# Two expert layers: results stored in block order, gathered where they are combined

## The chip, the core and the metric

The kernel runs on one core of one Trainium2 chip. A core has five engines that run beside each other and meet at semaphores: TensorE (PE in the profile; PEld is its weight load), VectorE (DVE), ScalarE (ACT), GpSimd (POOL) and SyncE (SP). Transfers between the chip's memory and the on-chip buffers are issued by an engine's queue and carried by 16 DMA engines. The metric is the device time of one launch in microseconds, as the median of several runs.

## The reference

A stack of four gated layers works on `x` of 32 x 64 tokens with 128 features. Each layer adds a gated attention over a context and a gated feed-forward part. In layers 1, 2 and 3 the feed-forward part is a mixture of eight experts, of which each token uses two. For layer 2, cut to what matters:

```python
probs = jax.nn.softmax(xf @ w_router, axis=-1)
topk_w, topk_idx = jax.lax.top_k(probs, TOP_K)          # TOP_K = 2
weights = sum of topk_w over the chosen experts
h = jax.nn.gelu(einsum('te,ieh->tih', xf, w1) + b1)     # 8 experts, 128 -> 512
out = einsum('tih,ihe->tie', h, w2) + b2                # 512 -> 128
out = sum(out * weights[..., None], axis=1)
x = x + jnp.tanh(g_ffn[2]) * out
```

Layer 1 has the same form without biases and with another weighting of the two experts. In layer 3 the gate has 128 outputs, so a token's two choices may lie outside the eight experts; in layers 1 and 2 each token has exactly two.

## The kernel before

All 2048 tokens lie in `m.x`, 128 to a tile, 16 tiles. The program is a row of stages, each a block of five instruction streams, with a barrier between stages. For an expert layer the stages are `router` (normalizes the tokens, writes them to the DRAM tensor `XN`, finds the two best experts), `dispatch` (sorts the 4096 pairs of token and expert into blocks of 128 that belong to one expert), `mlp` (the expert loop over these blocks) and `combine`.

`dispatch` runs on VectorE. For each pair it works out its place, `m.desti` (block times 128 plus slot), and from that, by small matmuls of one-hot tiles, for each slot of each block the token (`m.tok`) and the row of the result tensor `YS` that it belongs to (`m.goal`). A slot without a pair gets a spare row.

`mlp` has a step for each block, written once for each engine and software-pipelined: step b of TensorE does the result matmuls of block b (L1343), the hidden matmuls of block b+2 (L1351) and the transpose of block b+3's tokens (L1357). GpSimd in step b gathers the tokens of block b+4 from `XN` with an indirect transfer (L1250; a copy by VectorE, L1265, puts its indices in `idx_t`) and scatters the results of block b to `YS` with a second one (L1254; its indices come from a copy too, L1285). VectorE also copies the weights of the block's expert, whose number it loads into a register (L1268): first weights L1271, with biases L1274 in layers 2 and 3, second weights L1278, the second bias L1281; then it moves the result out of PSUM to `ys` (L1288, or L1291 with a bias). In its stream L1274 waits for the activations of block b+1, and the second weights of block b+1 come behind it. ScalarE copies the turned tokens (L1312) and does the activation (L1331, or four of L1323 with biases). `xg` and `ys` have two buffers each. The first blocks up to 1 are written out; all others run in a hardware loop of two blocks a turn, whose number of turns is loaded from `m.nbi`:

```python
            for b in range(-4, 2):
                step(b, b % 2)
            with eng.Fori(2, blocks, 2) as i:
                step(i, 0)
                step(i + 1, 1)
```

`combine` loads `YS`, in which row k * 2048 + token holds the token's k-th result, with four plain transfers (L1371) and adds both results to `x` with their weights (L1388), eight tiles at a time; then come the statistics of the next normalization (L1394, `row_stats`), whose power -0.5 is taken on GpSimd (`row_powers`, L127), and a few matmuls on TensorE that compute nothing (`warm_up`, L95).

Of the kernel before, what the change touches and what calls it, by code (L numbers as in the profile page):

```python
# [10 lines left out]
ACT, ALU = mybir.ActivationFunctionType, mybir.AluOpType  # L11
# [4 lines left out]
P = 128  # L16
# [17 lines left out]
GATHER_NUMBERS = range(210, 228)  # L34
# [1019 lines left out]
def dispatch(nc, m, layer, tg):  # L1054
# [3 lines left out]
    with sems(nc, f"d{layer}_", "chain", "marks_ready", "sums_done", "gap_ready", "exp_done", "hot_ready", "list_step") as s, nc.Block() as block:  # L1058
        @block.vector
        def _(dve):  # L1060
# [23 lines left out]
            nc.vector.tensor_reduce(m.valid[:, 0, :], by_tile(m.hot[0]), AX_X, ALU.add)  # L1084
            valid_done = mark(nc.vector.tensor_reduce(m.valid[:, 1, :], by_tile(m.hot[1]), AX_X, ALU.add))
# [39 lines left out]
            after(valid_done)  # L1125
            after(weights_done)
            nc.vector.tensor_tensor(m.wt[:], m.wt[:], m.valid[:], ALU.mult)
            token_done = mark(nc.vector.tensor_tensor(m.named[:], m.valid[:], m.con["token"].unsqueeze(1).to_broadcast([P, 2, T]), ALU.mult))
# [23 lines left out]
            after(token_done)  # L1152
            after(slot_done)
            for g in range(J // G):
# [8 lines left out]
                nc.vector.tensor_tensor(m.hot_blk[q][:], m.hot_f[q][:], over(m.named, NBX), ALU.mult).then_inc(s.hot_ready, 1)  # L1163
# [12 lines left out]
            both_done = mark(nc.vector.tensor_tensor(both, first, m.PT1[:, 0:NBX], ALU.add))  # L1176
# [3 lines left out]
            after(both_done)  # L1180
            where_done = mark(nc.vector.scalar_tensor_tensor(where, both, 0.5, m.con["spare"], ALU.is_lt, ALU.mult))
            first_done = mark(nc.vector.tensor_scalar(first, both, 1.0, 1.0, ALU.max, ALU.subtract))
            after(first_done)
            nc.vector.tensor_copy(m.tok[:], first)
            where_done = mark(nc.vector.tensor_tensor(where, where, first, ALU.add))
            both_done = mark(nc.vector.tensor_scalar(both, m.PT1[:, 0:NBX], 0.5, float(N), ALU.is_gt, ALU.mult))
            after(both_done)
            nc.vector.tensor_tensor(m.goal[:], where, both, ALU.add)
# [8 lines left out]
        def _(pe):  # L1197
# [5 lines left out]
            for g in range(J // G):  # L1203
                bank = (m.PT0, m.PT1)[g * G // T]
                pe.wait_ge(s.hot_ready, g + 1)
                for j in range(G):
                    out = nc.tensor.matmul(bank[:, 0:NBX], m.hot_slot[g % 2][:, j, :], m.hot_blk[g % 2][:, j, :],
                                           start=g * G % T + j == 0, stop=g * G % T + j == T - 1)
                out.then_inc(s.list_step, 1)
# [5 lines left out]
def mlp(nc, m, layer, W, b1=None, b2=None):  # L1215

# [8 lines left out]

    hT, z, ez = [pr[:, 0:F] for pr in m.probs], [pr[:, F:2 * F] for pr in m.probs], [m.PTs[:, i * F:(i + 1) * F] for i in range(2)]  # L1230
    with sems(nc, f"m{layer}_", *names) as s, nc.Block() as block:
        def run(eng, step):
            blocks = eng.value_load(m.nbi[0:1, 0:1], min_val=4, max_val=NB)
            for b in range(-4, 2):
                step(b, b % 2)
            with eng.Fori(2, blocks, 2) as i:
                step(i, 0)
                step(i + 1, 1)

        @block.sync  # L1240
        def _(sp):
            blocks = sp.value_load(m.nbi[0:1, 0:1], min_val=4, max_val=NB)
            settle(sp, (y_out[0], blocks * 8), (y_out[1], blocks * 8))

        @block.gpsimd
        def _(pool):
            def step(b, p):
                u, q = b + 4, p
                settle(pool, (s.idx_ready, u + 1), (s.xT_done, u - 1))
                nc.gpsimd.indirect_dma_start(m.xg[q][:], None, m.XN, bass.IndirectOffsetOnAxis(ap=m.idx_t[q][:], axis=0))\  # L1250
                    .then_inc(xg_in[q], 16)
                if live(b):
# [3 lines left out]
            pool.wait_ge(m.zeros_out, 16)  # L1256
# [3 lines left out]
        def _(dve):  # L1260
            def step(b, p):
                u, q = b + 4, p
                if not isinstance(u, int) or u >= 2:
                    arrived(dve, xg_in, u - 2, q)
                nc.vector.tensor_copy(m.idx_t[q][:], m.tok[:, tile_of(u)]).then_inc(s.idx_ready, 1)  # L1265
# [16 lines left out]
                if live(b):  # L1282
                    if not isinstance(b, int) or b >= 2:
                        arrived(dve, y_out, b - 2, p)
                    nc.vector.tensor_copy(m.goal_t[p][:], m.goal[:, tile_of(b)])  # L1285
                    upto(dve, s.y_done, b)
                    if b2 is None:
                        nc.vector.tensor_copy(m.ys[p][:], Y[p][:, 0:D]).then_inc(s.y_ready, 1)  # L1288
                    else:
                        upto(dve, s.b2_ready, b)  # L1290
                        nc.vector.scalar_tensor_tensor(m.ys[p][:], Y[p][:, 0:D], SELU_SCALE if selu else 1.0,  # L1291
# [44 lines left out]
        def _(pe):  # L1336
            def step(b, p):
# [16 lines left out]
                if live(u):  # L1354
                    arrived(pe, xg_in, u, q)
                    upto(pe, s.xgT_ready, u - 1)
                    nc.tensor.transpose(m.bankA[:, 0:P], m.xg[q][:], m.ident).then_inc(s.xT_done, 1)  # L1357
# [59 lines left out]

W_NAMES = ["q0", "k0", "v0", "o0", "q1", "k1", "v1", "o1", "g2", "v2", "o2", "q2", "k2", "q3", "k3", "v3", "o3"]
# [22 lines left out]
def program(nc, a, out):  # L1441
    with ExitStack() as c:
        def sb(name, shape, dt=F32):
# [4 lines left out]
        m.gather_sems = {(layer, n): [c.enter_context(nc.semaphore(f"{n}{layer}_{i}", num=next(numbers))) for i in range(2)]  # L1448
                       for layer in (1, 2, 3) for n in ("xg_in", "y_out")}
# [270 lines left out]
```

## Time and profile before

| | us |
|---|---|
| median of 3 runs | 912.36 (912.18 to 912.4) |
| the profiled execution | 911.26 |
| its span | 909.6 |
| TensorE busy | 596.9 (66%) |
| VectorE busy | 549.4 (60%) |
| GpSimd busy | 366.3 (40%) |
| ScalarE busy | 348.1 (38%) |
| L1250, 92 gathers on GpSimd | 91.2 busy |
| L1254, 80 scatters on GpSimd | 81.9 busy |

The rows further down come from one profiled execution. Times are microseconds from the start of its span. In a row of the time line the first number is the start, the second the time taken, then engine, line, operation, what it writes and reads, and how many instructions were merged (`x8`); in brackets is how long the engine stood idle before and what released it. "issue" is idle time for which the profile shows no release. A busy time of TensorE is modelled from its pipelined matmuls.

### The profile page before, as it was taken

The page shows a single profiled execution, that of the slowest core. Times are in us where ns is not written, and L with a number is a line of the kernel's source. Part 1 is how long each engine was busy: PE and PEld are TensorE (multiplying, and loading weights), DVE is VectorE, ACT ScalarE, POOL GpSimd, SP SyncE. Part 2 cuts the span into 40 slices and gives each one's busy share as a digit, 9 for nine tenths or more (in the row PEclk, how much of TensorE's full clock was granted, in tenths as well). Part 3 has the DMA queues.
Part 4 walks back from the last instruction along what each step waited for, and adds up shares of the span by engine and source line. Part 5 has one row for each costly group of instructions (what it writes and reads, how often), then busy time and mean ns, then how long its engine had stood idle before and what let it go on. Part 6 is the DMA issues. An engine that isn't in the chain of part 4 may idle for free. (4 is left out here: it accounts for less than half of the span.)

```text
span 909.6 us, 17290 instructions
## 1 busy us (share of the span) xinstructions
PE 596.9 (66%) x5363; PEld 458.5 (50%) x5363; DVE 549.4 (60%) x1789; ACT 348.1 (38%) x892; POOL 366.3 (40%) x404
## 2 busy tenths in 40 slices
PE   0799831389988177884299517888429997872550
PEld 0476620156766167773178516777306765451450
DVE  4399958636763944442646584565365776488454
ACT  0677536145651023232041104455305674550350
POOL 3388730255530067774100005777426642000340
PEclk9899955579995579998578558999858998886695
DMA  6000007440001011112330101111230000100115
GB/s 191 1 2 2 2 0 287 136 170 3 1 1 48 0 39 49 50 51 45 102 162 1 46 1 36 51 49 50 37 90 1 3 1 1 35 12 1 22 31 144
DMA packets 37244, 44.53 MB, mean 49 GB/s; under 512 B 4992, under 2 KB 29568, under 8 KB 36416
## 3 DMA queue, kind: packets, MB, share of 16 engines
q1 hardware_dynamic: 30816, 31.38, 10.8%
q0 software_dynamic: 5504, 11.28, 5.0%
q10 hardware_dynamic: 864, 1.10, 0.3%
q8 instruction: 34, 0.56, 0.3%
q14 instruction: 26, 0.21, 0.1%
HBM read 32.21 MB, written 11.53 MB: 48 GB/s over the span
## 5 line engine op out<-in xcount | busy, mean ns | idle before, releaser
L1250 POOL DMA_INDIRECT xg<-XN,idx_t x92 | 91.2, 991 | 196.0 <-DVE idx_t L1265 160.8
L255 POOL TENSOR_TENSOR kexp<-kT,consts 128x1024 f32<-128x1024 f32 x48 | 91.1, 1898 | 86.2 <-ACT qT L344 86.0
L1343 PE MATMUL PT<-w,probs 128*128 128x128 f32 x640 | 90.4, 285 | 23.2 <-issue 10.1
L1351 PE MATMUL S<-xgT,w 128*128 128x128 f32 x688 | 98.3, 289 | 2.1 <-ACT xgT L1312 2.1
L1343 PEld LDWEIGHTS PT<-w,probs 128*128 128x128 f32 x640 | 79.3, 195 | 31.1 <-issue 24.1
L1254 POOL DMA_INDIRECT YS<-ys,goal_t x80 | 81.9, 1023 | 29.8 <-issue 20.0
L1351 PEld LDWEIGHTS S<-xgT,w 128*128 128x128 f32 x688 | 90.1, 204 | 4.2 <-ACT xgT L1312 4.2
L173 DVE TENSOR_REDUCE rowmax<-S 128x16 f32<-128x1024 f32 x48 | 58.7, 1223 | 48.3 <-PE S L397 48.1
L1312 ACT COPY xgT<-bankA 128x128 f32<-128x128 f32 x89 | 23.7, 266 | 152.8 <-PE bankA L1357 152.8
L127 POOL TENSOR_TENSOR rstd<-x_base,minus_half 128x8 f32<-128x8 f32 (+1 forms) x12 | 17.7, 1477 | 148.9 <-DVE x_base L118 148.9
L95 PE MATMUL S<-wts,consts 128*128 128x512 f32 x30 | 25.1, 997 | 74.4 <-DVE x L1388 49.9
L412 PEld LDWEIGHTS PT<-consts,probs 128*128 128x128 f32 x384 | 42.1, 143 | 44.6 <-ACT probs L335 23.5
L455 PE MATMUL PT<-vexp,PTs 128*64 128x18 f32 x1536 | 55.3, 215 | 9.0 <-ACT PTs L305 6.6
L455 PEld LDWEIGHTS PT<-vexp,PTs 128*64 128x64 f32 x1536 | 52.8, 143 | 16.8 <-issue 16.8
L412 PE MATMUL PT<-consts,probs 128*128 128x128 f32 x384 | 53.9, 285 | 6.6 <-ACT probs L335 5.5
L335 ACT ACTIVATE probs<-probs 128x1024 f32<-128x1024 f32 x48 | 50.8, 1058 | 18.7 <-DVE probs L189 9.2
L1357 PE MATMUL bankA<-consts,xg 128*128 128x128 f32 x89 | 28.8, 323 | 44.3 <-DMA xg<-XN,idx_t 42.4
L1323 ACT ACTIVATE probs<-S,b 128x128 f32<-128x128 f32 x192 | 55.0, 374 | 0.0
L397 PE MATMUL S<-kexp,qT 64*64 64x512 f32 x384 | 54.7, 641 | 0.0
L305 ACT COPY PTs<-PT 128x1024 f32<-128x1024 f32 x32 | 32.4, 1013 | 50.2 <-issue 40.3
L95 PEld LDWEIGHTS S<-wts,consts 128*128 128x128 f32 x30 | 8.7, 314 | 84.3 <-DVE x L1388 50.3
L1271 DVE COPY w<-WA 128x512 f32 x50 | 22.0, 441 | 36.8 <-issue 20.2
(300 smaller groups left out, 1319.1 us busy)
## 6 DMA issues: line engine op xcount, KB each, us to landing
WA<-in_moe SPq DMA_DIRECT2D x1, 4096.0 KB, 14.5
WB<-in_moe SPq DMA_DIRECT2D x16, 256.0 KB, 5.9
WA<-in_moe SPq DMA_DIRECT2D x4, 1024.0 KB, 7.7
probs<-YS SPq DMA_DIRECT2D x6, 512.0 KB, 5.3
kexp<-YS SPq DMA_DIRECT2D x6, 512.0 KB, 6.3
YS<-xg SPq DMA_DIRECT2D x1, 2048.0 KB, 22.3
XN<-probs SPq DMA_DIRECT2D x6, 256.0 KB, 2.4
XN<-kexp SPq DMA_DIRECT2D x6, 256.0 KB, 2.3
```

What stands on the lines that cost most here:

```text
L95: nc.tensor.matmul(m.S[0][:, 0:F], m.ident, m.wts[:, 0:4, :].rearrange("p a b -> p (a b)"), start=True, stop=True)
L173: nc.vector.tensor_reduce(mx(u)[:], sc, AX_X, ALU.max).then_inc(s.max_done, 1)
L255: nc.gpsimd.tensor_tensor(m.kexp[u % 2][:], m.kT[u % 2][:].unsqueeze(1).to_broadcast([P, HALF, P]), m.head_mask.unsqueeze(2).to_broadcast( ...
L335: nc.scalar.activation(pr, pr, ACT.Exp, scale=scale).then_inc(s.exp_done, 1)
L397: out = nc.tensor.matmul(m.S[q][rows, h * F:(h + 1) * F], m.qT[q][half, rows], m.kexp[q][half, :, rows], start=not L1, stop=True)
L412: out = nc.tensor.transpose(m.PT[:, cc * P:(cc + 1) * P], m.probs[t % 2][:, cc * P:(cc + 1) * P], m.ident)
L455: out = nc.tensor.matmul(m.PT[64 * b:64 * b + 64, cc * VW:(cc + 1) * VW], turned, m.vexp[t % 4][:, b, cc * VW:(cc + 1) * VW], start=True, ...
L1250: nc.gpsimd.indirect_dma_start(m.xg[q][:], None, m.XN, bass.IndirectOffsetOnAxis(ap=m.idx_t[q][:], axis=0))\
L1254: nc.gpsimd.indirect_dma_start(m.YS, bass.IndirectOffsetOnAxis(ap=m.goal_t[p][:], axis=0), m.ys[p][:], None)\
L1323: out = nc.scalar.activation((z if selu else hT)[q][:, k * P:(k + 1) * P], H_[q][:, k * P:(k + 1) * P], ACT.Identity if selu else func[lay ...
L1343: out = nc.tensor.matmul(Y[p][:, 0:D], hT[p][:, k * P:(k + 1) * P], m.w2[p][:, k * D:(k + 1) * D], start=(k == 0), stop=(k == FC - 1))
L1351: out = nc.tensor.matmul(H_[q][:, k * P:(k + 1) * P], m.w1[q][:, k * P:(k + 1) * P], m.xgT[q][:], start=True, stop=True)
```

## The change

In layers 1 and 2 a result block is stored as it comes, block b to rows 128 b and on of a new DRAM tensor `YB`, by a plain transfer that SyncE issues. GpSimd issues only the gathers of tokens. The combining stage of these layers, `combine_by_gathers`, fetches for each tile and each of the two choices the 128 result rows by an indirect transfer with `m.desti` as index, 32 in all, into four pairs of buffers (in `m.ctx`, which is free by then), and adds each pair to `x` as it lands. Layer 3 keeps the old way.

With it come: the first 28 blocks of the loop are written out, and only those from 28 on run in the hardware loop; in the written-out part the gathers take their indices straight from `m.tok`, run five blocks ahead, and `xg` and `ys` have four buffers; `dispatch` leaves out what is not needed any more in layers 1 and 2 (`valid`, `named`, `goal`); the blocks of `YB` that may stay unwritten are zeroed once; `row_powers` runs on four groups of four tiles in place of two of eight.

```diff
@@ dispatch, vector
-            nc.vector.tensor_reduce(m.valid[:, 0, :], by_tile(m.hot[0]), AX_X, ALU.add)
-            valid_done = mark(nc.vector.tensor_reduce(m.valid[:, 1, :], by_tile(m.hot[1]), AX_X, ALU.add))
+            if layer == 3:
+                nc.vector.tensor_reduce(m.valid[:, 0, :], by_tile(m.hot[0]), AX_X, ALU.add)
+                valid_done = mark(nc.vector.tensor_reduce(m.valid[:, 1, :], by_tile(m.hot[1]), AX_X, ALU.add))
...
-            after(valid_done)
             after(weights_done)
-            nc.vector.tensor_tensor(m.wt[:], m.wt[:], m.valid[:], ALU.mult)
-            token_done = mark(nc.vector.tensor_tensor(m.named[:], m.valid[:], m.con["token"].unsqueeze(1).to_broadcast([P, 2, T]), ALU.mult))
+            if layer == 3:
...
-            both_done = mark(nc.vector.tensor_tensor(both, first, m.PT1[:, 0:NBX], ALU.add))
+            if layer == 3:
+                both_done = mark(nc.vector.tensor_tensor(both, first, m.PT1[:, 0:NBX], ALU.add))
...
+            if layer != 3:
+                nc.vector.tensor_scalar(m.tok[:], first, 1.0, 1.0, ALU.max, ALU.subtract)
+            else:
...
@@ mlp
+    in_order = not selu
+    written_out = PAIRS // P - 4 if in_order else 0
+    by_list = written_out + 4 if in_order else 0
+    ahead = 5 if in_order else 4
...
-            for b in range(-4, 2):
+            for b in range(-ahead, max(written_out, 2)):
                 step(b, b % 2)
-            with eng.Fori(2, blocks, 2) as i:
+            with eng.Fori(max(written_out, 2), blocks, 2) as i:
...
@@ mlp, sync
+                    settle(sp, (s.y_ready, b + 1))
+                    sp.dma_start(m.YB[rows, :], m.ys[place(b, p)][:]).then_inc(y_out[place(b, p)], 16)
...
@@ mlp, gpsimd
+                if in_order and isinstance(b, int):
+                    u = b + ahead
+                    if u < by_list:
+                        upto(pool, s.xT_done, u - 4 if u < written_out + 2 else u - 2)
+                        gather(u, u % 2, m.tok[:, u:u + 1])
+                else:
+                    u = b + 4
+                    settle(pool, (s.idx_ready, u + 1 - by_list), (s.xT_done, u - 1))
+                    gather(u, p, m.idx_t[p][:])
-                if live(b):
+                if live(b) and not in_order:
                     settle(pool, (s.y_ready, b + 1))
                     nc.gpsimd.indirect_dma_start(m.YS, bass.IndirectOffsetOnAxis(ap=m.goal_t[p][:], axis=0), m.ys[p][:], None)\
                         .then_inc(y_out[p], 16)
...
+def combine_by_gathers(nc, m, layer):
+
+    GROUPS = 4
...
+        @block.gpsimd
+        def _(pool):
+            for t in range(T):
+                upto(pool, s.joined, t - 4)
+                for k in range(2):
+                    nc.gpsimd.indirect_dma_start(m.yk[t % 4][k], None, m.YB, bass.IndirectOffsetOnAxis(ap=m.desti[:, k, t:t + 1], axis=0))\
+                        .then_inc(y_in[t % 4], 16)
+            row_powers(nc, pool, s, m, GROUPS)
...
+        @block.vector
+        def _(dve):
+            for t in range(T):
+                xt = m.x[:, t, :]
+                dve.wait_ge(y_in[t % 4], (t // 4 + 1) * 32)
+                nc.vector.scalar_tensor_tensor(xt, m.yk[t % 4][0], m.wt[:, 0, t:t + 1], xt, ALU.mult, ALU.add).then_inc(s.half_added, 1)
+                upto(dve, s.half_added, t)
+                nc.vector.scalar_tensor_tensor(xt, m.yk[t % 4][1], m.wt[:, 1, t:t + 1], xt, ALU.mult, ALU.add).then_inc(s.joined, 1)
+                upto(dve, s.joined, t)
+                last = nc.vector.bn_stats(m.bn6[:, t, :], xt)
+                if t % GROUPS == GROUPS - 1:
+                    last.then_inc(s.bn_done, 1)
+                    row_stats(nc, dve, s, m.work, m.bn6, slice(t + 1 - GROUPS, t + 1), t // GROUPS)
+            row_offsets(nc, dve, s, m, GROUPS)
...
+        @block.tensor
+        def _(pe):
+            upto(pe, s.joined, T - 1)
+            warm_up(nc, m, 3 if layer == 1 else 2)
...
+            sp.dma_start(m.YB[PAIRS:(NB + 1) * P, :].rearrange("(b p) d -> p b d", p=P),
+                         m.xg[0][:].unsqueeze(1).to_broadcast([P, E + 1, D])).then_inc(m.zeros_out, 16)
```

On GpSimd the loop of layer 1 and what follows it stood so before (the words name what is written and read; `xg` are gathered tokens, `ys` results, `ISA` and the register rows set up the loop; the part between the branch to L1236 and the comparison is one turn, two blocks):

```order
L1250 DMA xg<-XN,idx_t 128x128 x5
L1254 DMA YS<-ys,goal_t 10240x128
L1250 DMA xg<-XN,idx_t 128x128
L1254 DMA YS<-ys,goal_t 10240x128
L1236 UNCONDITIONAL_BRANCH
L1236 ISA
L1250 DMA xg<-XN,idx_t 128x128
L53 REGISTER_ALU
L1254 DMA YS<-ys,goal_t 10240x128
```

And now:

```order
L1286 DMA xg<-XN,tok 128x128 x32
L1254 UNCONDITIONAL_BRANCH
L1254 ISA
L1286 DMA xg<-XN,idx_t 128x128
L53 ISA
L1286 DMA xg<-XN,idx_t 128x128
L1254 REGISTER_ALU
L1254 COMPARE_AND_BRANCH
L1249 UNCONDITIONAL_BRANCH
L1478 UNCONDITIONAL_BRANCH
L1483 DMA ctx<-YB,desti 128x128 x32
L127 TENSOR_TENSOR rstd<-x_base,minus_half 128x4 x4
```

The scatters are gone from the loop, 32 gathers of tokens stand in a row ahead of it, and behind the barrier stand the 32 gathers of results with the four powers behind them.

On VectorE a block of layer 1 in the loop stood so before (`eb` is the table of experts, `w` the copied weights):

```order
L1265 ISA
L1265 COPY idx_t<-tok 128x1
L1268 ISA
L1268 TENSOR_LOAD eb
L1268 ISA x2
L1271 ISA
L1271 COPY w<-WA 128x512
L1278 ISA
L1278 COPY w<-WA 128x512
L61 ISA
L1285 ISA
L1285 COPY goal_t<-goal 128x1
```

A written-out block now:

```order
L1317 TENSOR_LOAD eb
L1317 ISA x2
L1320 ISA
L1320 COPY w<-WA 128x512
L1327 ISA
L1327 COPY w<-WA 128x512
L1342 COPY ys<-PT 128x128
```

The two index copies are gone and nothing stands between the second weights and the move of the result.

On SyncE, which before only waited in this stage, now stand the stores:

```order
L1251 TENSOR_LOAD nbi
L1251 ISA x2
L1269 DMA YB<-ys 128x128 x28
L1254 UNCONDITIONAL_BRANCH
L1254 ISA
L1269 ISA
L1269 DMA YB<-ys 128x128
L1266 ISA
L1269 ISA
L1269 DMA YB<-ys 128x128
```

28 of them are written out, the others stand in the loop, two a turn.

## Rows read from the trace of the kernel before

**Rows 1.** Stretches: length, busy us of PE, PEld, DVE, ACT, POOL; granted clock; DMA.

```profile
329.20:420.90 91.70, 75.25 (x601) 68.59 (x599) 43.49 (x176) 26.79 (x70) 70.37 (x71) 1.00 0.19 50
420.90:429.20 8.30, 0.33 (x1) 0.14 (x1) 0.00 (x0) 0.77 (x2) 1.53 (x2) 0.66 0.10 18
429.20:451.80 22.60, 4.91 (x6) 1.85 (x6) 13.81 (x61) 1.49 (x2) 3.34 (x2) 0.52 0.37 93
...
649.30:657.70 8.40, 0.33 (x1) 0.14 (x1) 0.01 (x1) 1.31 (x5) 1.63 (x2) 0.67 0.11 21
657.70:680.10 22.40, 3.78 (x4) 1.17 (x4) 13.81 (x61) 1.49 (x2) 3.34 (x2) 0.51 0.37 94
```

**Rows 2.** Groups of GpSimd in 329.2 to 420.9: busy us, mean ns | idle before.

```profile
L1254 POOL DMA_INDIRECT YS<-ys,goal_t x35 | 35.8, 1022 | 10.7 <-issue 9.4 <-PE bankA L1357 1.2
L1250 POOL DMA_INDIRECT xg<-XN,idx_t x36 | 35.6, 990 | 12.4 <-issue 6.4 <-DVE ys L1288 4.3 <-PE bankA L1357 1.7
```

**Rows 3.** Time line of layer 1's loop: TensorE early and later, VectorE's last result.

```profile
328.75 1.06 PE L1351 MATMUL S<-xgT,w 128*128 128x128 f32 x8
329.65 0.27 PE L1357 MATMUL bankA<-consts,xg 128*128 128x128 f32 x1
329.75 1.06 PE L1343 MATMUL PT<-w,probs 128*128 128x128 f32 x8
330.65 0.61 PE L1351 MATMUL S<-xgT,w 128*128 128x128 f32 x4
...
376.57 1.06 PE L1343 MATMUL PT<-w,probs 128*128 128x128 f32 x8
...
379.32 0.93 PE L1343 MATMUL PT<-w,probs 128*128 128x128 f32 x6 [0.56 <-issue]
...
420.58 0.28 DVE L1288 COPY ys<-PT 128x128 f32<-128x128 f32 x1
```

**Rows 4.** Time line of layer 2's loop: its second block, its last result.

```profile
555.97 1.15 ACT L1323 ACTIVATE probs<-S,b 128x128 f32<-128x128 f32 x4
555.98 1.13 PE L1343 MATMUL PT<-w,probs 128*128 128x128 f32 x8 [0.21 <-DVE w L1278]
...
557.27 0.20 DVE L1274 COPY b<-b_all 128x4 f32 x1 [0.31 <-ACT probs L1323]
557.48 0.43 DVE L1278 COPY w<-WB 128x512 f32 x1
...
558.14 0.37 PE L1343 MATMUL PT<-w,probs 128*128 128x128 f32 x1
...
649.03 0.28 DVE L1291 SCALAR_TENSOR_TENSOR ys<-PT,b_row 128x128 f32<-128x128 f32 x1
```

**Rows 5.** GpSimd's drains at the loops' ends (ns min/median/max); layer 1's last scatter.

```profile
L1231 POOLq DRAIN  x3: 3209/7473/7523, 421.5 to 887.6; - x3
...
421.75 0.99 POOL L1254 DMA_INDIRECT YS<-ys,goal_t  x1 [0.30 <-issue]
```

**Rows 6.** Time line of VectorE, the first and the last of dispatch's tail.

```profile
315.89 0.21 DVE L1173 COPY ebc<-PT 128x48 f32<-128x48 f32 x1
...
317.23 0.21 DVE L1188 TENSOR_TENSOR goal<-ebc 128x48 int32<-128x48 f32 x1
```

**Rows 7.** Time line of GpSimd, the first two gathers of layer 1, ahead of the loop.

```profile
319.29 1.21 POOL L1250 DMA_INDIRECT xg<-XN,idx_t  x1 [36.93 <-DVE idx_t L1265]
...
320.81 0.97 POOL L1250 DMA_INDIRECT xg<-XN,idx_t  x1 [0.30 <-issue]
```

**Rows 8.** Transfers issued from 300 to 480 us: count, median us to landing.

```profile
xg<-XN,idx_t POOLq DMA_INDIRECT x40, 2.6
YS<-ys,goal_t POOLq DMA_INDIRECT x36, 2.3
```

**Rows 9.** A power of four tiles (450 to 520 us); time line of layer 1's combining stage.

```profile
L127 POOL TENSOR_TENSOR rstd<-x_base,minus_half 128x4 f32<-128x4 f32 x4 | 4.0, 1007 | 52.7 <-DVE x_base L118 52.7
...
446.65 4.91 PE L95 MATMUL S<-wts,consts 128*128 128x512 f32 x6 [24.95 <-DVE x L1388]
```

## What I predict, and why

> **What bounds the kernel now.** I read the table of stretches first, cut at the barriers of layers 1 and 2 [rows 1]. Layer 1's expert loop is the 91.7 us stretch in which TensorE's granted clock is 1.00 (the upper level, 2.4 GHz). TensorE is busy for 75.25 us of it and GpSimd for 70.37 us, so busy time alone names no bound. Two GpSimd rows do [rows 2]: 36 gathers of 990 ns and 35 scatters of 1022 ns, and ahead of most of them an idle 0.30 us that nothing releases. Together (0.99 + 0.30) + (1.02 + 0.30) = 2.61 us a block, and 91.7 us over 35 blocks is 2.62. GpSimd has no free moment: it is the loop's bound.
>
> TensorE alone would be faster. In one undisturbed stretch [rows 3] the hidden matmuls (L1351) take 0.90 us from start to start, the transpose (L1357) 0.10, the result matmuls (L1343) 0.90: 1.90 us a block. At the turn of the hardware loop it is slower: from 376.57 to 379.32, 2.75 us, of which 0.56 stands under "issue", so a pair costs 1.90 + 2.75 = 4.65.
>
> Layer 2 has its biases, and there another chain shows in its first blocks, before GpSimd is full [rows 4]: four activations (555.97, 1.15 us), the bias copy at 557.27, which waits for them, the copy of the second weights at 557.48, which stands behind it on VectorE, and the result matmuls at 558.14. From one block's result matmuls to the next, 555.98 to 558.14, is 2.16 us.
>
> Behind the loop come 8.3 and 8.4 us in which nearly nothing is busy, then the combining stage with 22.6 and 22.4 us [rows 1]. The wait is GpSimd's own drain: 7.47 and 7.52 us in layers 1 and 2, 3.21 in layer 3 (the line counts three) [rows 5]. The last scatter runs from 421.75 to 422.74 and the drain began at 421.5, so it lasts 6.3 us past the scatter.
>
> **The change part by part**, for layer 1 and layer 2.
>
> *Dispatch.* The tail from L1173 to L1188 starts its 11 small operations between 315.89 and 317.23 [rows 6], 0.13 us each; six go, 0.8 us. Two more go in the middle, 0.2. The two reductions stand beside a TensorE sum that VectorE waits for anyway, and cost nothing; if that cover were gone they would give 0.7 more. **-1.0 and -1.0.**
>
> *First gather.* It waits for an index copy today. Reading its index from `tok`, it starts perhaps 0.3 us sooner (an estimate, between 0 and 0.6; the gather at 319.29 in [rows 7] stands idle until that copy). **-0.3 and -0.3.**
>
> *Loop.* GpSimd keeps one gather a block, 0.99 + 0.30 = 1.29 us, and is no longer the bound; four buffers let a gather start four transposes ahead, about 7.6 us, against 2.6 us to its landing [rows 8]. The store goes to SyncE's queue. Queued behind its waits there is nothing until the loop's end; the nearest row for its landing is today's scatter, 2.3 us [rows 8], and a buffer is wanted again four blocks later. What is late next is TensorE in layer 1 and the bias chain in layer 2. The first 28 blocks are now unrolled, so the loop turn is paid only in the last 8 (layer 1 runs 36 blocks, one scatter each [rows 8]; layer 2 too, by the page's 80 scatters less layer 3's 8). Layer 1, from block 1's result matmuls to the last VectorE result: today 329.75 to 420.86, 91.1 us [rows 3]. After: 26 blocks of 1.90 (49.4), four pairs of 4.65 (18.6), 1.5 for the last matmuls and copy: 69.5. **-21.6.** Layer 2: today 555.98 to 649.31, 93.3 us [rows 4]. After: 26 blocks of 2.2 (57.2), eight of 2.4 (19.2; the chain plus part of the loop turn, an estimate), 2.4 at the end: 78.8. **-14.5.** Bounds: 1.9 to 2.6 us a block in each, the latter today's.
>
> *End of the loop.* No scatter is left, and GpSimd's last gather is issued about a block before the end. No row says what the drain counts. If it goes with the number of indirect transfers (76 for 6.3 us, layer 3's 20 for about 2.0 if its last scatter takes the same 1.2 of the drain), 40 gathers leave 3.3 us, and the barrier comes some 3.7 us after the last result; if it belongs to scatters, the store's landing sets 3.0. I take 3.7, nearer to the row with both kinds. **-4.6 and -4.7**, between -5.3 and 0.
>
> *Combining stage.* Today four large loads land early and VectorE does the rest. After, 32 gathers of 64 KB stand in a row on one engine. Unrolled gathers in the prologue, with their indices ready, still keep the 0.30 us [rows 7], 0.97 + 0.30 = 1.27 apiece. First gather 0.6 us after the barrier, 31 x 1.27 + 0.97 = 40.3, so the last is issued at 40.9; it lands 1.6 later; two multiply-adds, 0.7: the last join is at 43.2. Today, 5.2 us follow the last join (446.65 to 451.8). Of that the `pow` shrinks from 1.64 to 1.01 [rows 9] and the statistics from eight tiles to one, leaving 3.2; a drain of 32/76 of 6.3 us adds 2.6, and the warm-up on TensorE, which is 4.91 us today [rows 9], runs beside it. I take 5.4. Sum 48.6 us: **+26.0 and +26.2.** Bounds of a gather: 1.27 and 1.51, the shorter and the longer of [rows 7]; of the drain: none and 6.3 us.
>
> The page "DMA: Bandwidth & Descriptors" of the Trainium skill speaks against this part (section "Rules for kernel authors"): coalesce, since "under 64 KB you're paying mostly overhead", and its section on the anatomy of a SWDGE transfer fits 2.0 us plus bytes over 436e3, an estimate of 2.15 us for each of these. Paid one after another that would be 69 us instead of 41. The rows show a landing 2.6 us after issue but an issue every 1.27 us, so most of that overhead overlaps here.
>
> *Hidden for nothing.* The zeros for `YB` (0.6 MB more) follow the 2 MB for `YS` on SyncE's queue in the first layer's feed-forward stage, where that queue has nothing behind them. If that cover were gone they would cost what a quarter of the `YS` zeros takes.
>
> Sum: -2.0 - 0.6 - 21.6 - 14.5 - 9.3 + 52.2 = **+4.2 us**. The profiled execution took 911.26 us (span 909.6), 1.1 below the median of 912.36; the change moves the median to **916.6**.
>
> **The rivals.**
> 1. *The drain belongs to scatters.* Then no long drain is left: -0.7 us at each loop's end, -0.2 and -1.3 at the ends of combining (warm-up first). Time 913.7, within 0.2%. For it: layer 3 has few scatters and a short drain. Against: it has few gathers too.
> 2. *Faster: layer 2's loop runs at TensorE's pace.* If with less on GpSimd and no index copies VectorE gets its second weights ready before TensorE asks, layer 2's blocks take 1.9 us: 26 x 0.3 and a little of the rest, -8.4, 908.2. It decides from the point at which activations, bias copy and weight copy fit in one block of TensorE. Against it: the 2.16 us was read where GpSimd was not yet full.
> 3. *Faster: the 0.30 us closes.* If it belongs to waits and not to the transfer, 2 x 31 x 0.3 = -18.6: 898. Against: [rows 7], where the second gather's index had been ready for long.
> 4. *Slower: gathers of 1.4 us in combining*, half way to the longest: 2 x 31 x 0.13 = +8.1: 924.7.
> 5. *Slower: gathers one after another*, at 2.6 us each: 2 x 31 x 1.33 = +82: 999. It would need one gather in flight; the four slots allow eight. The page's rule on small transfers is this case.
>
> **How the numbers follow.** Forecast 0.50, rivals 0.20, 0.15, 0.05, 0.08, 0.02. A measurement of this kernel can tell about 0.2%, 1.8 us, from no change. The forecast is a difference of two large terms, each good to some 3 us, so of its 0.50 I count 0.40 as slower, 0.08 as the same; of rival 1's 0.20, 0.12 as the same, 0.04 each way; rivals 2 and 3 are faster, 4 and 5 slower. That gives faster 0.26, same 0.20, slower 0.54. The range, 907 to 926, takes in rivals 1, 2 and 4 and leaves out 3 and 5. The forecast's own range is 912 to 921.
>
> **What would show it.** Blocks of 1.9 us in layer 1 and 2.2 in layer 2 up to block 28; hidden matmuls that no longer wait for gathers; GpSimd's 32 gathers 1.27 us apart; combining stages of 48 to 49 us; the drain at the loop's end mostly behind the last blocks, and one of about 3 us behind the last `pow`. The forecast is wrong if unrolled code brings "issue" gaps on TensorE or VectorE, if the gathers' spacing differs by 0.1 us (6 us in all), or if layer 2 leaves its chain.

## The result, and the profile after

The change made the kernel slower: 921.5 us against 912.27 measured beside it, a ratio of 1.010 (95% interval 1.0074 to 1.0126). Measured once more, against other executions of the kernel before, the ratio was 1.0089 (1.0049 to 1.013). The execution profiled after took 921.26 us (span 919.2), the one before 911.26 (span 909.6).

The table of stretches of the kernel after, with the columns of [rows 1]; for each of layers 1 and 2 the way to the first result, the loop from first to last result, its end, and the combining stage:

```profile
318.50:330.02 11.52, 6.31 (x29) 5.62 (x30) 2.46 (x6) 3.29 (x7) 7.05 (x7) 0.53 0.16 35
330.02:400.05 70.03, 68.37 (x601) 67.10 (x600) 37.46 (x114) 26.81 (x70) 33.87 (x33) 1.00 0.27 65
400.05:405.30 5.25, 0.77 (x5) 0.39 (x4) 0.28 (x2) 0.77 (x2) 0.56 (x1) 0.92 0.18 32
405.30:453.20 47.90, 4.90 (x6) 1.85 (x6) 19.91 (x73) 1.49 (x2) 34.34 (x36) 0.51 0.17 44
544.80:556.79 11.99, 7.00 (x36) 6.06 (x36) 3.65 (x12) 4.56 (x15) 6.93 (x7) 0.59 0.19 40
556.79:636.25 79.46, 71.99 (x595) 67.43 (x595) 49.59 (x184) 46.03 (x175) 32.33 (x33) 1.00 0.23 57
636.25:640.40 4.15, 0.00 (x1) 0.00 (x0) 0.28 (x2) 1.31 (x5) 0.00 (x0) 0.94 0.20 32
640.40:688.30 47.90, 3.78 (x4) 1.18 (x4) 19.87 (x73) 1.49 (x2) 34.40 (x36) 0.50 0.17 44
```

In layer 1's loop TensorE is now busy for 68.4 of 70.0 us, where it was 75.25 of 91.70 [rows 1], and GpSimd only for 33.9. In layer 2's loop TensorE still idles for 7.5 us. The combining stages have doubled, to 47.9 us, and there GpSimd is the busiest engine. Its groups of instructions in layer 1's loop (line, names, count | busy us, mean ns | idle us before, and its releaser), which answer to [rows 2], and in the first combining stage:

```profile
L1286 POOL DMA_INDIRECT xg<-XN,tok x25 | 26.2, 1048 | 25.4 <-PE bankA L1411 25.4
L1286 POOL DMA_INDIRECT xg<-XN,idx_t x8 | 8.2, 1028 | 10.8 <-PE bankA L1411 8.8 <-DVE idx_t L1314 2.0
...
L1483 POOL DMA_INDIRECT ctx<-YB,desti x32 | 30.2, 943 | 14.9 <-issue 9.4 <-SPq L1475 5.4
```

In the loop GpSimd now waits for TensorE. In combining its 32 gathers stand 0.94 us each with 0.30 between them, as the unrolled ones of [rows 7] did; the time line of GpSimd shows the period of 1.25 us:

```profile
406.03 0.94 POOL L1483 DMA_INDIRECT ctx<-YB,desti  x1 [5.42 <-SPq L1475]
407.27 0.94 POOL L1483 DMA_INDIRECT ctx<-YB,desti  x1 [0.31 <-issue]
408.52 0.94 POOL L1483 DMA_INDIRECT ctx<-YB,desti  x1 [0.30 <-issue]
```

GpSimd's drains after (duration in ns, min/median/max; first and last start), at the ends of the three loops, which answers to [rows 5], and at the ends of the two combining stages:

```profile
L1249 POOLq DRAIN  x3: 3732/5460/5579, 399.4 to 896.6; - x3
...
L1249 SPq DRAIN  x3: 7/7/7, 405.1 to 899.7; - x3
...
L1475 POOLq DRAIN  x2: 3737/3737/3737, 449.3 to 684.4; - x2
```

The second line is SyncE's. Behind the loop it waits for the landing of its stores, and in layer 1 it reaches the barrier at 405.1 us, as late as GpSimd's drain, which runs from 399.4 to 405.0.

Where layer 2's loop spends its time shows its time line from one block's result matmuls to the next:

```profile
567.60 1.08 PE L1397 MATMUL PT<-w,probs 128*128 128x128 f32 x8
...
567.96 1.15 ACT L1377 ACTIVATE probs<-S,b 128x128 f32<-128x128 f32 x4
...
569.26 0.17 DVE L1323 COPY b<-b_all 128x4 f32 x1 [0.72 <-ACT probs L1377]
...
569.47 0.43 DVE L1327 COPY w<-WB 128x512 f32 x1
...
569.99 1.13 PE L1397 MATMUL PT<-w,probs 128*128 128x128 f32 x8 [0.32 <-issue]
```

It is the chain of [rows 4]: activations, bias copy, copy of the second weights, result matmuls. Here it takes 2.39 us; in this execution short and long blocks alternate, 1.92 and 2.45 us by VectorE's results, 2.185 in the mean.

### The profile page after: what moved, and what is told of

Its sections match the earlier page's. It is cut to its first block and busy times, and to the rows that moved or that the text cites. A ratio compares the mean times of both kernels' runs of the same rounds, so it can differ in the third digit from the quotient of the medians.

```text
span 919.2 us, 16422 instructions
## 1 busy us (share of the span) xinstructions
PE 588.6 (64%) x5363; PEld 459.2 (50%) x5363; DVE 545.6 (59%) x1657; ACT 347.6 (38%) x892; POOL 357.2 (39%) x400
## 5 line engine op out<-in xcount | busy, mean ns | idle before, releaser
L1286 POOL DMA_INDIRECT xg<-XN,tok x64 | 63.8, 997 | 139.1 <-issue 75.9
L95 PE MATMUL S<-wts,consts 128*128 128x512 f32 x30 | 25.7, 1020 | 118.0 <-DVE x L1494 94.0
L1397 PEld LDWEIGHTS PT<-w,probs 128*128 128x128 f32 x640 | 80.7, 198 | 19.7 <-issue 18.6
L1286 POOL DMA_INDIRECT xg<-XN,idx_t x28 | 29.6, 1056 | 114.1 <-DVE idx_t L1314 100.0
L1483 POOL DMA_INDIRECT ctx<-YB,desti x64 | 60.4, 944 | 29.4 <-issue 18.9
L127 POOL TENSOR_TENSOR rstd<-x_base,minus_half 128x4 f32<-128x4 f32 (+1 forms) x16 | 19.4, 1216 | 102.4 <-DVE x_base L118 102.4
L335 ACT ACTIVATE probs<-probs 128x1024 f32<-128x1024 f32 x48 | 50.8, 1058 | 18.8 <-DVE probs L189 9.3
L1320 DVE COPY w<-WA 128x512 f32 x50 | 21.6, 432 | 37.8 <-PE S L1405 27.8
```

Of the source, the lines that this page charges most:

```text
L95: nc.tensor.matmul(m.S[0][:, 0:F], m.ident, m.wts[:, 0:4, :].rearrange("p a b -> p (a b)"), start=True, stop=True)
L335: nc.scalar.activation(pr, pr, ACT.Exp, scale=scale).then_inc(s.exp_done, 1)
L1286: nc.gpsimd.indirect_dma_start(m.xg[place(u, q)][:], None, m.XN, bass.IndirectOffsetOnAxis(ap=idx, axis=0))\
L1397: out = nc.tensor.matmul(Y[p][:, 0:D], hT[p][:, k * P:(k + 1) * P], m.w2[p][:, k * D:(k + 1) * D], start=(k == 0), stop=(k == FC - 1))
L1483: nc.gpsimd.indirect_dma_start(m.yk[t % 4][k], None, m.YB, bass.IndirectOffsetOnAxis(ap=m.desti[:, k, t:t + 1], axis=0))\
```

## The experiments

Diffs are against the changed kernel unless said otherwise. "Stage" below is barrier to barrier.

**The same kernel again**, no edit.

> The changed kernel itself, unaltered, for one question: the traces differ by 10.0 us, but the stages that the change touches (dispatch, loop and combining of layers 1 and 2) differ by only 6.4; the first attention (+1.7) and layer 3 (+1.8) make up most of the rest, though their instructions are the same. Theory A: that part is TensorE's clock rising or falling at another moment in one execution, so in a second execution the first attention ends anywhere between 120.9 and 122.6 us, and the time scatters by 2 us round 920. Theory B: it belongs to the change (another layout of code or data), so the first attention ends at 122.6 again and the time is 921.3 to 921.7.

917.61 us in the median (913.33 to 921.93), ratio 1.0089. Its profiled execution spans 911.3 us, 7.9 less than the first one of the same program: 1.5 in the first attention, 2.8 in the linear attention, 1.6 and 1.1 in the loops' stages, the rest in small pieces. Theory A stands for the first attention (100.4 us, 100.6 before, 101.9 in the first execution): in 10 us near its start TensorE's granted clock is 0.77 here, 0.74 before and 0.62 in the first execution. Layer 3's dispatch did not go back. Its first 8 us in the tables of before, of this run and of `few_out` below, with TensorE's granted clock in the column behind POOL's busy time (0.50 is the lower level, 1.00 the upper):

```profile
824.30:832.30 8.00, 0.71 (x4) 0.52 (x4) 7.65 (x34) 0.00 (x0) 0.00 (x0) 0.63 0.00 1
```

```profile
824.50:832.50 8.00, 1.22 (x4) 0.93 (x4) 6.86 (x33) 0.00 (x0) 0.00 (x0) 0.50 0.00 1
```

```profile
841.20:849.20 8.00, 0.71 (x4) 0.52 (x4) 7.61 (x34) 0.00 (x0) 0.00 (x0) 0.62 0.00 1
```

The four sums on which VectorE waits take 1.22 us at the lower level and 0.71 where the clock falls later; the stage takes 18.4 us in the first and 17.6 in the second case. Both occur with the change in place, so the stage's code does not decide it; what differs with the time is the clock.

**Half the gathers, and twice the gathers**, in the combining stages.

```
-                for k in range(2):
+                for k in range(1):     # half_gathers
+                for k in range(4):     # double_gathers: 2 and 3 repeat 0 and 1 into spare rows
...
```

`half_gathers` leaves out the second result of each token.

> Leaves out half of the combining gathers of layers 1 and 2: 16 instead of 32 each, and the second addition takes the first row again (so part of the computation is left out; the two additions still run). Theory A: GpSimd's row of gathers, 1.25 us apart, sets the stage. 16 gathers: first one 0.75 us behind the barrier, 15 x 1.25 + 0.94, then 1.5 for the landing and 0.7 for the additions: last join 22.6 us behind the barrier against 42.7. Behind it warm-up on TensorE ends 4.9 (layer 1) and 3.8 us (layer 2) later: stages of 27.7 and 26.7 us against 48.0 and 47.9; time 921.5 - 41.5 = 880. The drain: if it goes with the number of indirect transfers (2.70 us past the last power for 32), it is 1.35 past it. Rival: the drain has a fixed price, 2.7 past the last power again, and layer 2's stage is 27.6. Rival on the gathers: transfers land at a pace of their own or VectorE sets it; then the stage stays over 35 us.

> Each combining gather of layers 1 and 2 twice, the second into rows that nobody reads: 64 a stage. Theory A: 63 x 1.25 + 0.94 + 0.75 + 2.2: last join 82.6 us behind the barrier, and a drain 64 x 0.084 = 5.4 us past the last power (which comes 2.3 behind the last join): stages of about 90.4 us, time 921.5 + 85 = 1006. Rival (drain of a fixed price): 2.7 past the last power, stages of 87.7, time 1001. Rival (the gap of 0.30 us between gathers belongs to the waits for free slots, not to the transfer): the second two of each four follow at 0.95 us, the stage is 80 us.

878.76 and 1003.25 us, one run each. The stages, and the drains behind their last powers, first with 16, then with 64 gathers:

```profile
402.80:431.20 28.40, 5.25 (x6) 1.85 (x6) 18.55 (x73) 1.49 (x2) 19.32 (x20) 0.52 0.14 37
617.20:644.20 27.00, 3.78 (x4) 1.17 (x4) 18.62 (x73) 1.49 (x2) 19.31 (x20) 0.50 0.14 39
```

```profile
L1475 POOLq DRAIN  x2: 2431/2431/2431, 427.0 to 641.5; - x2
```

```profile
405.30:496.00 90.70, 5.42 (x6) 1.85 (x6) 19.80 (x73) 1.49 (x2) 64.52 (x68) 0.51 0.18 46
678.60:769.10 90.50, 3.78 (x4) 1.17 (x4) 19.78 (x73) 1.49 (x2) 64.61 (x68) 0.50 0.18 46
```

```profile
L1475 POOLq DRAIN  x2: 6351/6354/6356, 489.5 to 762.6; - x2
```

Expected were 27.7 and 26.7 us, and 90.4: theory A. The row of gathers sets the stage, 1.25 us for each, and neither landing nor VectorE nor free slots do. The drain is counted: past the end of the last power (1.04 us behind its start) 1.39, 2.69 and 5.31 us for 16, 32 and 64 gathers, 0.0817 us each.

**Layer 2's bias copy later.** Diff, of VectorE's step in `mlp`:

```
-                    if biased:
-                        upto(dve, s.z_ready if selu else s.hT_ready, b + 1)
+                    if biased and selu:
...
                         nc.vector.scalar_tensor_tensor(ys, ...).then_inc(s.y_ready, 1)
+                u, q = b + 3, 1 - p
+                if biased and not selu and live(u):
+                    upto(dve, s.hT_ready, b + 1)
+                    nc.vector.tensor_copy(m.b1[q][:], b1[:, bass.ds(e1 * FC, FC)]).then_inc(s.b1_ready, 1)
```

> Layer 2's copy of the first biases moved on VectorE from ahead of the copy of the second weights to behind the move of the result; nothing else. Theory A: layer 2's written-out blocks alternate between 1.92 and 2.45 us (2.185 in the mean) because the weight copy stands on VectorE behind a bias copy that waits for ScalarE's four activations. With the copy out of its way each block takes TensorE's 1.90, so 27 x 0.285 = 7.7 us less, and perhaps 0.2 a block in the loop part: time 921.5 - 8 = 913.5. Rival: ScalarE, with four activations and a copy a block (1.8 us), or VectorE with 1.7 us of work, is next, and the block stays above 2.1 us: time over 919.

907.98 us; against the kernel before 0.9978 (0.9944 to 1.0011), so the loss is gone, and a gain is not shown. Layer 2's loop from first to last result takes 69.67 us instead of 79.46, and its time line now reads:

```profile
561.71 0.28 DVE L1345 SCALAR_TENSOR_TENSOR ys<-PT,b_row 128x128 f32<-128x128 f32 x1
561.97 0.17 DVE L1350 COPY b<-b_all 128x4 f32 x1
...
562.21 1.06 PE L1401 MATMUL PT<-w,probs 128*128 128x128 f32 x8
...
563.61 0.28 DVE L1345 SCALAR_TENSOR_TENSOR ys<-PT,b_row 128x128 f32<-128x128 f32 x1
...
564.10 1.06 PE L1401 MATMUL PT<-w,probs 128*128 128x128 f32 x8
```

1.89 us from block to block, TensorE's pace. The bias chain was the bound of layer 2's loop, and nothing else stood between it and TensorE's own pace.

**Fewer and more blocks written out.**

```
-    written_out = PAIRS // P - 4 if in_order else 0
+    written_out = 4 if in_order else 0              # few_out
+    written_out = PAIRS // P if in_order else 0     # all_out; SyncE also waits for all stores of buffers 0 and 1
```

> Only the first 4 blocks of the expert loops of layers 1 and 2 are written out, not 28; the rest runs in the hardware loop with two buffers, as the last 8 blocks do in the changed kernel. Theory A: the loop gains by two steps, the scatters that leave GpSimd and the turn of the loop that is paid less often. 24 blocks fall back from 1.90 to 2.33 us in layer 1 (a pair of 4.65 against 3.80: +10.2) and from 2.19 to about 2.57 in layer 2 (+9.2): loops of layers 1 and 2 longer by 10 and 9 us than in the changed kernel (whose stages are 85.2 to 86.8 and 94.5 to 95.5). Rival: with the scatters gone nothing is left that binds in the loop, and the writing out is worth under 2 us a layer.

> 32 blocks written out (the least that can occur) in place of 28, so 4 of 36 stay in the hardware loop. Theory A: 2 x 0.85 = 1.7 us less in layer 1, 4 x 0.38 = 1.5 in layer 2: 3.2 less than the changed kernel. Rival: the entry into the loop, where GpSimd waits for index copies that the written-out part did not need (the gathers after the list come 5.7 us late in the trace of after), costs a fixed time and moves along with the border: then at most 1 us is gained in all.

With 4 blocks written out 928.54 us, one run. Layer 1's and layer 2's loop and loop end:

```profile
325.98:399.72 73.74, 70.92 (x602) 67.67 (x601) 39.88 (x137) 26.80 (x70) 34.37 (x34) 1.00 0.25 61
399.72:408.80 9.08, 0.57 (x4) 0.25 (x3) 0.28 (x2) 0.77 (x2) 0.23 (x1) 0.67 0.09 15
...
559.16:641.39 82.23, 74.16 (x595) 67.60 (x595) 49.63 (x208) 46.87 (x176) 33.01 (x34) 1.00 0.22 55
641.39:650.30 8.91, 0.00 (x0) 0.00 (x0) 0.28 (x2) 1.23 (x5) 0.00 (x0) 0.71 0.09 15
```

Neither theory A's numbers nor the rival's 2 us held. The loops grew by 3.7 and 2.8 us, not by 10 and 9: a pair in the hardware loop takes about 4.1 us in layer 1, so the turn of the loop costs 0.3, not 0.85. The stages grew by more, because SyncE checks each pair of stores once more behind the loop, 0.44 us a turn, and here for 16 turns instead of 4. With 32 written out (911.73 us, ratio to before 0.9979, 0.995 to 1.0008) the loops are 68.30 and 77.40 us, 1.7 and 2.1 less. That is about theory A's size, but not for its reason, since a turn costs 0.3 us. By VectorE's results in layer 1, the four blocks that are written out here took 2.65, 1.84, 2.45 and 1.83 us in the changed kernel, the first of them at the entry into the hardware loop; here they take 1.90 each. The last three blocks took 2.74, 2.10 and 2.78 us there and take 2.78, 2.75 and 1.97 here. So the entry's cost did not move along with the border, as the rival had it, and the slow end stays. Why the last blocks are slow was not tried.

**No drain**, in the changed kernel and in the kernel before.

```
-    with sems(nc, f"m{layer}_", *names) as s, nc.Block() as block:
+    with sems(nc, f"m{layer}_", *names) as s, nc.Block(no_gpsimd_drain=in_order) as block:
...
-    with sems(nc, f"k{layer}_", "half_added", "joined", *STATS) as s, nc.Block() as block:
+    with sems(nc, f"k{layer}_", "half_added", "joined", *STATS) as s, nc.Block(no_gpsimd_drain=True) as block:
...
-            upto(pe, s.joined, T - 1)
+            upto(pe, s.joined, T - 3)
```

(In the kernel before the first of the three alone, for layers 1 and 2.)

> The drain of GpSimd at the ends of the loop and of the combining stage of layers 1 and 2 is left out (what the transfers bring is awaited by semaphores anyway), and the warm-up of TensorE starts two tiles earlier, so that it is not what ends last. Theory A: the drain is a price per indirect transfer (0.082 us: 1.39, 2.70 and 5.31 us past the last power for 16, 32 and 64), paid wherever a drain comes and not if none comes: combining 2.4 us shorter in each layer; at the loop's end the landing of the last store takes its place, so 0 to 1 us there; in all 5 to 7 less than the changed kernel. Theory B: the work behind the drain has to be done and falls to the next drain: the linear attention's end and attention 3's end then wait for 72 x 0.082 = 5.9 us, less what other engines hide there; in all within 2 us of the changed kernel, or slower.

> The kernel before, with GpSimd's drain at the end of the loops of layers 1 and 2 left out. It costs each candidate for the saving at the loop's end: before, the drain ran 6.3 us past the last scatter, and the scatter itself lands about 2.3 us past its issue. Theory A (price per transfer, gone if no drain comes): the barrier comes 4 to 4.5 us earlier in both layers; but the combining stage ends with a drain of its own that then counts 76 transfers, 6.2 us, behind the last power: +5.5 there. In all -9 + 11 = +2 us against before. Theory B (the drain waits for the landing of what is in flight and nothing more): -9 us, nothing given back.

922.19 us (ratio to before 1.0112, 1.0042 to 1.0182) and 912.56 (1.001, 0.9978 to 1.0042): nothing gained in either. The combining stages shrink to 45.5 us as expected, and then the next drain pays. In the changed kernel the one at the end of the linear attention, first as it is and then without the drains before it, and that of attention 3, the longest of the three in its line (808 ns at most before):

```profile
L678 POOLq DRAIN  x1: 1121/1121/1121, 508.3 to 508.3; - x1
```

```profile
L678 POOLq DRAIN  x1: 7015/7015/7015, 497.2 to 497.2; - x1
...
L154 POOLq DRAIN  x3: 565/797/6714, 122.4 to 773.6; - x3
```

And in the kernel before at the ends of combining (1741 and 1744 ns with the drain in its place):

```profile
L1364 POOLq DRAIN  x3: 41/7966/7972, 443.8 to 891.1; - x3
```

5.89 us more for 72 transfers, 6.2 for 76: 0.082 us each again. That is theory A's price with theory B's consequence, as `before_no_drain` had it: the work is owed and the next drain on GpSimd collects it.

**The change in layer 1 alone**: the conditions of `dispatch` and `mlp` on layer 3 become conditions on layers 2 and 3, and layer 2 calls `combine`.

> The change in layer 1 alone; layer 2 dispatches, loops and combines as before. By the stages of the traces layer 1 pays for itself (dispatch -0.8, loop with its end -24.8 to -26.4, combining +25.4), and layer 2 does not (-1.2, -18.0 to -19.0, +25.7). Theory A: the loss is layer 2's, whose blocks are held at 2.19 us by the bias chain: this kernel is within 2 us of the kernel before. Rival: the loss is spread over the whole program (layout, clock, layer 3): 3 us or more above before.

909.45 us, ratio 0.9999 (0.9959 to 1.0039). Layer 1 pays for itself; the loss was layer 2's. The interval reaches to 3.6 us above before, so by itself it only just leaves room for the rival's 3 us; the stages further down (-0.2 and -1.8 us for layer 1, +7.0 and +6.0 for layer 2) and `bias_later` say the same as theory A.

**A version from these findings**: the later bias copy, 32 blocks written out, the earlier warm-up, and GpSimd's written-out gathers ahead of its load of the number of blocks. `best_hidden` and `best_one_power` add explicit drains:

```
             run: GpSimd in mlp
+                for b in range(-ahead, written_out):
+                    step(b, b % 2)
                 blocks = pool.value_load(m.nbi[0:1, 0:1], min_val=PAIRS // P, max_val=NB)
...
+                        if u % 8 == 3 and u > 8:
+                            nc.gpsimd.drain()      # best_hidden alone: in the loops
...
+            nc.gpsimd.drain()      # best_hidden, best_one_power: behind the last combining gather
-            row_powers(nc, pool, s, m, GROUPS)
```

> The changed kernel with four small edits: layer 2's copy of the first biases behind the move of the result (-8.8 us in layer 2's stage in its own run), 32 blocks written out (-1.7 and -1.5 by the block times), GpSimd's gathers ahead of its load of the number of blocks (the load and its checks take 0.75 us ahead of the first gather of each layer: -0.6 each), TensorE's warm-up in the combining stage two tiles earlier (0 alone, as the drain ends at the same time). Theory A: these add, 13 us less than the changed kernel, 6 to 7 less than the kernel before: ratio to before about 0.993. Rival: layer 2's faster blocks and the longer list meet GpSimd's gathers (1.25 us each) or SyncE's stores next, and less than half of it is seen: ratio 0.998 or more.

> The same with explicit drains on GpSimd where other engines are waited for anyway: behind gathers 11, 19, 27 and 35 of each loop, and behind the last combining gather, ahead of the powers, of which twelve tiles now go in one instruction. Theory A: the drain is a price of 0.082 us for each indirect transfer since the last drain, paid at the next one; 8 transfers cost 0.7 us in a loop whose gathers run four blocks ahead, so nothing waits; the drain at the loop's end falls from 5.4 to about 2 us and the landing of the last store ends the stage (-1 to -2.5 a layer); in combining 2.7 us of drain run while the last rows land and are added, -2 a layer. In all 6 to 9 us less than best. Theory B: a drain also waits for the landing of all that is in flight, about 2.6 us, and holds the gathers behind it: four such stops a loop, but with four buffers each gather has about 5 us to spare; if that is not enough, the loop's blocks at 12, 20 and 28 show gaps and the gain is under 4 us.

> As best, but in the combining stages GpSimd drains explicitly behind its last gather and then computes the powers of all 16 tiles in one instruction; no drain is written into the loops (in best_hidden those behind the 35th gather held the gathers of the loop part up by 3.3 us, and the power of 12 tiles took 2.30 us and stood ahead of the last one). Theory A: the drain's price is paid once, at the next drain, and can be hidden: it ends 2.95 us behind the last gather as in best_hidden, 0.7 ahead of the last statistics; the power of 16 tiles takes 1.64 us as in the kernel before; the drain at the end of the stage is 0.08 past it. Last power's end 2.3 us behind the statistics instead of 1.1 + 2.69: stages of 46.0 us against 48.0, so 4 less than best: about 900, ratio to before 0.987. Rival: the power of 16 tiles takes 2.9 us, as in the very first stage, since what stands beside it slows it: stages of 47.2, 1.5 less than best in all.

903.86 us, ratio to the kernel before 0.9912 (0.988 to 0.9944): faster than both. The stages of the loops and of combining, and the first gather of layer 1, which no longer stands behind the load (0.84 us behind the barrier instead of 1.66):

```profile
318.60:403.50 84.90, 75.24 (x631) 73.59 (x631) 40.09 (x116) 30.85 (x79) 41.36 (x40) 0.92 0.25 60
403.50:451.50 48.00, 5.21 (x6) 1.85 (x6) 19.99 (x73) 1.49 (x2) 34.21 (x36) 0.54 0.16 44
539.50:623.20 83.70, 74.18 (x631) 72.55 (x631) 47.32 (x192) 51.70 (x193) 41.11 (x40) 0.95 0.25 61
```

```profile
319.45 1.21 POOL L1288 DMA_INDIRECT xg<-XN,tok  x1 [35.27 <-POOLq L1058]
```

`best_hidden` lost against it (907.62 us, 0.9967, 0.9936 to 0.9999), by a stop that I had not counted: its fourth drain stands just ahead of the hardware loop, ended 4.6 us after its start and held the load of the number of blocks and the next gather, and one block of layer 1 took 6.8 us. In combining the price did move: the drain behind the last gather ran 2.95 us past it, and the one at the stage's end only 0.08 past the last power. But a power of twelve tiles, 2.30 us, then stood ahead of the last one, and 0.8 us a layer were left. `best_one_power` came to 903.58 us (0.9906, 0.9882 to 0.9929), within the scatter of `best`; its rival held:

```profile
446.15 2.93 POOL L1501 TENSOR_TENSOR rstd<-x_base,minus_half 128x16 f32<-128x16 f32 x1 [3.76 <-DVE x_base L118]
```

The 1.64 us of the expectation was a misreading: that row of the kernel before is of eight tiles. Four take 1.01, eight 1.64, sixteen 2.93, so one long power behind the drain gives back what the drain no longer takes, all but 0.5 us a layer.

## Why the prediction came out as it did

The forecast of a loss held, and the time lies in the range, but 921.5 is 4.9 us above the 916.6. By stages, barrier to barrier, in us for layer 1 and layer 2, in the two executions of the changed kernel, each against the same profile of before (the 6.4 us in the expectation of `same_again` were cut at VectorE's drains; at the barriers it is 6.8):

| term | predicted | first execution | second execution |
|---|---|---|---|
| dispatch | -1.0, -1.0 | -0.8, -0.8 | -0.8, -0.8 |
| way to the first result | -0.3, -0.3 | +0.2, +0.3 | -0.7, -0.2 |
| loop | -21.6, -14.5 | -21.6, -13.6 | -22.1, -14.1 |
| end of the loop | -4.6, -4.7 | -3.4, -4.6 | -3.6, -4.7 |
| combining | +26.0, +26.2 | +25.4, +25.7 | +25.4, +25.8 |
| sum of both layers | +4.2 | +6.8 | +4.2 |

**Bound and loop.** That GpSimd bound both loops and that TensorE would in layer 1 is shown: blocks of 1.90 us in layer 1, TensorE busy for 68.4 of 70.0 us. That the bias chain would bind layer 2 is shown by `bias_later`; rival 2, which had layer 2 at TensorE's pace, fails for the changed kernel and comes true by moving one copy. The term for the last eight blocks was right in size (four pairs of 4.65, 18.6; measured 18.8 in layer 1) by luck, for a wrong reason: `few_out` puts the loop's turn at 0.3 us, and most of the time lies in the entry and the last blocks.

**First gather.** This step failed. "It starts perhaps 0.3 us sooner": it starts 1.66 us behind the barrier in layer 1 and 1.32 in layer 2, as before. Not the index copy held it, but GpSimd's own load of the number of blocks; `best` shows it, with 0.84 and 0.72. The differences in the table come from the moment at which TensorE's clock rises on this way.

**End of the loop.** Layer 2's term was right, layer 1's 1.0 to 1.2 us too large. I had the last gather "about a block before the end"; it starts 0.6 us ahead of the last result in layer 1 and 1.45 in layer 2. And 40 transfers left the drain 4.2 to 4.4 us past the end of the last gather, where the price by count gives 3.3. With 4 to 12 transfers (`best_hidden`) it is still 1.8 to 3.3, so transfers in flight seem to have a part in it; how large was not separated. Nor was the drain alone there: SyncE's wait for its stores, which the prediction put at 3.0 us behind the last result, ended at 405.1 us in layer 1 of the first execution, 5.0 behind it and as late as the drain, and 0.3 to 1.2 us ahead of the drain at the other three ends. So a shorter drain by itself could have given at most 1.2 us at an end.

**Combining.** Right to 0.7 us: gathers 1.25 us apart (1.27 taken), a drain of 2.69 (2.6 taken). Rivals 1, 3, 4 and 5 are excluded: the drain is counted by transfers, by gathers alone (`half_gathers`, `double_gathers`) as by gathers and scatters (`before_no_drain`), the 0.30 us stayed at 64 gathers, and the spacing did not grow. On rival 5: by the profile the combining gathers land 2.5 us after issue, 1.6 behind the end of their rows of 0.94 us, but one starts every 1.25 us, also in a row of 64. So landings overlap and the sum goes by issues. The Trainium skill, "DMA: Bandwidth & Descriptors", section "Anatomy of one DMA — SWDGE (gpsimd) path", gives 2.0 us plus bytes over 436e3 a transfer, 2.15 for 64 KB as an estimate: the trace is near it for one transfer and shows that it isn't paid one after another. The Trainium skill, "Perfetto Trace Analysis", section "DMA Instruction — SWDGE (GPSIMD)", takes the profile's end of such an instruction for the writing of the last descriptor; the 1.6 us agree.

**What the sum missed.** The second execution gives the predicted 4.2 for the changed stages, the first 6.8. The spans differ from that of before by 9.6 and 1.7 us, so the rest lies in stages that the change does not touch: +2.8 in the first execution, -2.5 in the second, with the same instructions and, where the tables above show it, TensorE's clock at another level. The prediction had no term for that, and its own range of 912 to 921 was too narrow for it. The two medians stand 9.2 and 6.95 us above before, both over the 4.2; whether a few us of that come with the change, for instance through what TensorE did ahead of a stage, stays open.

## What to carry to other kernels

When work moves from a loop's bounding engine to a serial stage behind the loop, price the loop by the next bound and the stage by the moved instructions' full period, here 32 x 1.25 us against what the loop gave back; then look at which order of small copies makes the next bound, since one copy's place was worth as much as the whole loss. In these runs each indirect transfer carries a debt of 0.08 us to GpSimd's next drain: leaving a drain out only moved it, and an extra one gained time only where GpSimd held nothing up. Compare stage by stage over more than one execution before a few us are put down to the change.

## What I had not expected of the hardware

- GpSimd's drain grows linearly with the indirect transfers since the last one, also when they landed long ago: past the end of a power 0.08, 1.39, 2.69, 5.31, 5.97 and 6.30 us for 0, 16, 32, 64, 72 and 76 of them.
- A power on GpSimd takes 1.01, 1.64, 2.30 and 2.93 us for 4, 8, 12 and 16 tiles of statistics: 0.16 a tile.
- One program's executions differ by over 8 us of 920 (913.33 to 921.93). Of the 7.9 us between two traces 5.2 lie in stages without a change; where it was looked at, TensorE's clock rose or fell at another moment.
